# A two-layer decoder: attention heads in two 64-row halves, score and maximum products interleaved

**Profile.** How to read it: one execution, slowest core, us unless ns; L and a number is a source line. 1 busy time by engine, 2 the same in 40 slices (tenths; PEclk the granted TensorE clock), 3 DMA queues, 4 the chain that set the end, 5 groups by cost and what they waited for, 6 DMA issues and landing times. The chain is left out here.

```text
span 836.0 us, 16127 instructions
## 1 busy us (share of the span) xinstructions
PE 692.5 (83%) x5500; PEld 487.1 (58%) x5500; DVE 566.2 (68%) x1257; ACT 406.9 (49%) x848; POOL 419.5 (50%) x522
## 2 busy tenths in 40 slices
PE   7799999999999976999960866767799999777962
PEld 5356566656665565788850535666446665466752
DVE  5577687878888737454536878995477788735643
ACT  5347567767776701655531451101147677635530
POOL 6333433653651234777744439932353552434774
PEclk9579999999999968999985896979779999967986
DMA  6433323644642010111123100001565642010114
GB/s 183 116 91 98 105 86 90 148 103 105 149 107 40 3 51 9 52 55 52 53 76 85 23 2 1 1 0 48 135 157 125 141 118 60 2 51 20 52 55 122
DMA packets 73148, 62.05 MB, mean 74 GB/s; under 512 B 10058, under 2 KB 65034, under 8 KB 72906
## 3 DMA queue, kind: packets, MB, share of 16 engines
q1 hardware_dynamic: 69102, 52.90, 25.6%
q0 software_dynamic: 3968, 8.13, 3.1%
HBM read 34.39 MB, written 26.18 MB: 72 GB/s over the span
## 5 line engine op out<-in xcount | busy, mean ns | idle before, releaser
L624 DVE TENSOR_REDUCE self_cross_mx<-self_cross_maxP 128x2 f32<-128x512 f32 x256 | 163.2, 681 | 57.7 <-PE self_cross_maxP L716 56.8
L553 ACT ACTIVATE self_cross_prob<-self_cross_scoresP 128x512 f32<-128x512 f32 x256 | 139.6, 603 | 42.2 <-PE self_cross_scoresP L738 41.2
L716 PE MATMUL self_cross_maxP<-stackK,stackQ 96*128 96x256 bf16 x512 | 103.9, 287 | 7.2 <-DMA stackK<-part_scratch 3.7
L624 DVE TENSOR_REDUCE relative_mx<-relative_maxP 128x2 f32<-128x512 f32 x128 | 82.4, 684 | 33.7 <-PE relative_maxP L716 33.0
L738 PE MATMUL self_cross_scoresP<-stackQ,stackK 98*128 98x256 bf16 x512 | 97.9, 275 | 4.9 <-DMA stackQ<-self_cross_mparts 4.7
L553 ACT ACTIVATE relative_prob<-relative_scoresP 128x512 f32<-128x512 f32 x128 | 69.8, 599 | 25.5 <-PE relative_scoresP L738 24.9
L436 POOL TENSOR_TENSOR self_cross_parts<-self_cross_qk,self_cross_parts 128x512 bf16<-128x512 f32 x15 | 17.3, 1154 | 118.8 <-ACT self_cross_parts L523 56.6
L1301 POOL DMA_INDIRECT result_rows<-ffn_y,ffn_put x62 | 61.0, 984 | 22.1 <-issue 15.5
L1296 POOL DMA_INDIRECT stackQ<-token_rows,ffn_take x62 | 60.0, 968 | 23.5 <-issue 17.1
L753 PE MATMUL self_cross_outP<-self_cross_prob,Vp 128*32 128x256 f32 x1024 | 69.1, 388 | 1.2 <-ACT self_cross_prob L553 1.1
L1527 DVE TENSOR_TENSOR ffn_hlo<-ffn_hTP,ffn_hhi 128x512 fp32r<-128x512 f32 (+1 forms) x62 | 36.6, 590 | 46.4 <-ACT ffn_hhi L1384 46.4
(11 more groups left out here) (354 smaller groups left out, 1583.7 us busy)
## 6 DMA issues: line engine op xcount, KB each, us to landing
stackQ<-part_scratch SPq DMA_DIRECT2D x48, 192.0 KB, 3.3
part_scratch<-self_cross_parts SPq DMA_DIRECT2D x32, 192.0 KB, 2.4
stackK<-part_scratch SPq DMA_DIRECT2D x32, 192.0 KB, 4.8
part_scratch<-self_cross_parts SPq DMA_DIRECT2D x32, 128.0 KB, 2.3
self_cross_raw<-experts SPq DMA_DIRECT2D x8, 512.0 KB, 3.7
ffn_late<-result_rows SPq DMA_DIRECT2D x12, 256.0 KB, 4.0
part_scratch<-relative_parts SPq DMA_DIRECT2D x16, 192.0 KB, 3.0
relative_raw<-experts SPq DMA_DIRECT2D x8, 384.0 KB, 3.2
```

The costliest lines, as they stand in the source:

```text
L553: act.activation(prob[q % 2][:, m % QUAD, :, :].rearrange("p b c -> p (b c)"), scoresP[m % SBANKS][:, :, :].rearrange("p b c -> p (b c)"), ...
L624: dve.tensor_reduce(mx[v % 2][:, :, k:k + 1], maxP[m % 2][:, :, :], AX.X, ALU.max).then_inc(s_max, 1)
L716: ins = pe.matmul(maxP[m % 2][:, c, :], stackQ[v % STACKS][0:ROWS_MAX, k, c * P:(c + 1) * P], stackK[v % STACKS][0:ROWS_MAX, head_of(v, k) ...
```

**Old kernel.**

| what | before |
|---|---|
| median of 3 runs | 835.14 us (831.54 to 838.38) |
| profiled execution: its own time | 837.76 us |
| profiled execution: its span | 836.0 us |
| mean granted TensorE clock | 0.886 of full speed |
| TensorE busy | 692.5 us (83%) |
| VectorE busy | 566.2 us (68%) |
| ScalarE busy | 406.9 us (49%) |
| GpSimd busy | 419.5 us (50%) |
| `self_cross` maximum products | from 21.5 to 274.4 us |
| `relative` maximum products | from 590.8 to 712.3 us |

**Task.**

```python
x = x + attn0(layernorm(x))         # one K and V head, shared by 16 query heads
x = x + xattn0(layernorm(x), ctx)   # 16 heads, biases on q, k, v and out
x = x + ffn0(layernorm(x))          # top 2 of 8 experts, gelu
x = x + attn1(layernorm(x))         # attention across the batch, with a dynamic convolution
x = x + xattn1(layernorm(x), ctx)   # 16 heads, a bias by relative position
x = x + ffn1(x)                     # nearest of 8 centroids, gated silu
# one head of attn0, xattn0 and xattn1:
scores = q @ k.T / sqrt(8)          # (256, 256)
out = softmax(scores) @ v           # (256, 8)
```

**Modification.** The stacks hold 8 heads in partitions 0 to 63 and 8 heads in partitions 64 to 127, instead of 16 heads in the same 96 or 98 rows. Maxima and scores go through the heads in an order that alternates between the halves, and the scores now follow seven heads behind, so that a maximum product and the score product beside it lie in opposite halves; TensorE issues the four matmuls of the two in turn. There are four stacks instead of three. From pass 3 on GpSimd makes the normed rows. Warming products are put in ahead of the first load, the output weights and the value bias come later, in the new order of heads, the bias product moves to tick 5, and the front of the feed-forward part gets buffers of its own instead of spare stacks, so that the across phase no longer clears two stacks. Steps of `TICK` move by some heads.

```diff
-ROWS_MAX = 96
-ROW_M = 96
-ROWS_ALL = 98
+ROWS_MAX = ROWS_QK + 6
+ROW_M = ROWS_MAX
+ROWS_ALL = ROW_M + 2
+HALF = 64
+HH = H // 2
-STACKS = 3
+STACKS = 4
-SCORES_LAG = 6
+SCORES_LAG = 7
 TICK = (
...
-    (1, "norm", 2, 0),
-    (2, "pv", -2, 2),
+    (0, "ont", -3, 0),
+    (0, "read_ont", -3, 0),
+    (0, "norm", 2, 0),
+    (0, "pv", -2, 1),
+    (3, "out", -3, 0),
+    (3, "read_out", -3, 0),
     (3, "xnt", 2, 0),
+    (3, "pv", -2, 2),
     (3, "load", 1, 0),
     (5, "read_xnt", 2, 0),
-    (7, "qk", 2, 0),
-    (7, "read_qk", 2, 0),
+    (8, "pv", -2, 3),
+    (8, "qk", 2, 0),
+    (8, "read_qk", 2, 0),
+    (8, "ot", -2, 0),
+    (8, "stat", 3, 0),
...
+    (13, "fin", -2, 0),
+    (13, "read_fin", -2, 0),
+    (13, "pv", -1, 0),
+    (13, "v", 2, 0),
+    (14, "read_v", 2, 0),
...
-WARM_THIRD = 64
+WARM_THIRD = 44
+WARM_LOADS = 38
+POOL_NORM = 3
+def head_at(k):
+    return HH * (k % 2) + QUAD * (k // HH) + 2 * (k % QUAD // 2) + k // QUAD % 2
+def max_head_at(k):
+    return HH * (k % 2) + k // 2
+def rows_of(head, count):
+    return slice(HALF * (head // HH), HALF * (head // HH) + count)
...
+                elif kind == "norm" and v >= POOL_NORM:
+                    pool.wait_ge(s_stat, stats(v))
+                    pool.wait_ge(s_newton, NEWTON_STEPS * stats(v))
+                    normalise(pool, v)
...
                 if kind == "warm":
+                    if v == 1:
+                        pe.wait_ge(s_spill, 96)
...
+            def max_half(m, c):
+                v, k = divmod(m, H)
+                h = max_head_at(k)
+                rows = rows_of(h, ROWS_MAX)
+                return pe.matmul(maxP[m % 2][:, c, :], stackQ[v % STACKS][rows, h % HH, c * P:(c + 1) * P],
+                                 stackK[v % STACKS][rows, keys_of(v, h), :], start=True, stop=True)
+            def scores_half(m, c):
+                v, k = divmod(m, H)
+                h = head_at(k)
+                rows = rows_of(h, ROWS_ALL)
+                return pe.matmul(scoresP[m % SBANKS][:, c, :], stackK[v % STACKS][rows, keys_of(v, h), c * P:(c + 1) * P],
+                                 stackQ[v % STACKS][rows, h % HH, :], start=True, stop=True)
...
+                elif kind == "heads":
+                    ahead = H * v + k if v < n else None
+                    behind = H * (v - 1) + k - SCORES_LAG
+                    if not 0 <= behind < H * n:
+                        behind = None
+                    if ahead is not None:
+                        if k < 2:
+                            pe.wait_ge(s_load[k], loaded(v))
+                        if ahead >= 2:
+                            pe.wait_ge(s_max, ahead - 1)
+                        max_half(ahead, 0)
+                    if behind is not None:
+                        if behind % H == 0:
+                            if ahead is not None:
+                                max_half(ahead, 1).then_inc(s_max_mm, 1)
+                            pe.wait_ge(s_mrows, 32 * (behind // H + 1))
+                        if behind >= SBANKS:
+                            pe.wait_ge(s_exp, behind - SBANKS + 1)
+                        scores_half(behind, 0)
+                    if ahead is not None and (behind is None or behind % H):
+                        max_half(ahead, 1).then_inc(s_max_mm, 1)
+                    if behind is not None:
+                        scores_half(behind, 1).then_inc(s_scores, 1)
...
-        yield ([sb(f"stackQ{i}", [P, H, S], BF16) for i in range(STACKS)],
-               [sb(f"stackK{i}", [ROWS_ALL, H, S], BF16) for i in range(STACKS)],
+        yield ([sb(f"stackQ{i}", [P, HH, S], BF16) for i in range(STACKS)],
+               [sb(f"stackK{i}", [P, HH, S], BF16) for i in range(STACKS)],
```

More of the change, by code:

```diff
@@ L140 @@
 DRAIN = (
[L141 to L145, removed]
+    (0, 4, ("fstat", range(0, 6))),
+    (0, 4, ("froot", range(0, 1))),
+    (0, 12, ("fnorm", range(0, 6))),
+    (1, 4, ("fstat", range(6, 7))),
+    (1, 4, ("froot", range(1, 2))),
     (1, 0, ("fscale", range(0, 6))),
@@ L148, with group_at @@
     (1, 1, ("fcopy", range(0, 2))),
[L149 to L152, removed]
-)
+    (1, 4, ("fturn", range(2, 4))),
+    (1, 4, ("fcopy", range(2, 4))),
+    (1, 6, ("fturn", range(4, 6))),
+    (1, 6, ("fcopy", range(4, 6))),
+)
+POOL_NORM = 3
+BO_AT = 5
+LATE_WEIGHTS = (
+    (1, 9, "wo", 0),
+    (2, 9, "wo", 1),
+    (3, 9, "bv", 0),
+    (BO_AT, 1, "bvw", 0),
+    (BO_AT, 4, "bo", 0),
+)
+def head_at(k):
+    return HH * (k % 2) + QUAD * (k // HH) + 2 * (k % QUAD // 2) + k // QUAD % 2
+def group_at(k):
+    return 2 * (k % 2) + k % QUAD // 2
+def max_head_at(k):
+    return HH * (k % 2) + k // 2
+def rows_of(head, count):
+    return slice(HALF * (head // HH), HALF * (head // HH) + count)
 def attention_steps(n):
@@ L180, in attention_steps @@
     add("warm", 0, WARM_THIRD)
+    add("warm", 1, WARM_LOADS)
     for kind in ("load", "weights_in", "fload"):
         add(kind, 0)
-    for t in range(n + 2):
+    for t in range(n + 3):
         for h in range(H):
@@ L192, in attention_steps @@
             for at, kind, dv, k in TICK:
-                if at == h and (kind != "stat" or t + dv >= B):
+                if at + (t == 0 and kind == "norm") == h and (kind != "stat" or t + dv >= B):
                     add(kind, t + dv, k)
@@ L196, in attention_steps @@
                         add("root", t + dv)
+            for dt, at, kind, v in LATE_WEIGHTS:
+                if t == dt and at == h:
+                    out.append((kind, v, 0))
             for dt, at, (kind, units) in DRAIN:
@@ L270, in attention_phase @@
         s_w = sem("s_w")
+        s_wo = [sem(f"s_wo{i}") for i in range(len(layers))]
         s_bvw = sem("s_bvw")
@@ L312, in attention_phase, with keys_of, values_of, loaded @@
         SPLITS = WEIGHT_PIECES * E // n
-        n_w = sum(4 + (4 if i in biased else 0) for i in range(len(layers))) - 4
+        n_w = sum(3 + (2 if i in biased else 0) for i in range(len(layers))) - 3
         def layer(v):
             return layers[v // B]
-        def head_of(v, h):
+        def keys_of(v, h):
+            return 0 if layer(v)["mqa"] else h % HH
+        def values_of(v, h):
             return 0 if layer(v)["mqa"] else h
[L322 to L330, removed]
+        def loaded(v):
+            return 32 * (v + 1)
         def stats(v):
@@ L355, in fill_ones @@
         def fill_ones(eng, done, i, k):
-            rows = stackK[i][ROW_M:ROWS_ALL, :, :].rearrange("p h q -> p (h q)").bitcast(F32)
-            eng.memset(rows, ONES_BF16).then_inc(done, 1)
+            eng.memset(stackK[i][:, :, :].rearrange("p h q -> p (h q)").bitcast(F32), ONES_BF16).then_inc(done, 1)
             eng.wait_ge(done, k + 1)
@@ L381, in load @@
                 elif first_load:
-                    sp.wait_ge(s_zeros, 2 * (v + 1))
+                    sp.wait_ge(s_zeros, v + 1)
+                    sp.wait_ge(s_kones if v < 2 else s_kones2, v % 2 + 1)
                 sp.wait_ge(s_spill, 96 * (v + 1))
                 for half in range(2):
-                    lo = half * H // 2
-                    sp.dma_start(stackQ[v % STACKS][0:ROWS_QK, lo:lo + H // 2, :],
-                                 scratch[v % 2, 0].rearrange("s (d h) q -> (s d) h q", h=H)[:, lo:lo + H // 2, :])\
+                    lo = half * HH
+                    at = half * HALF
+                    sp.dma_start(stackQ[v % STACKS][at:at + ROWS_QK, :, :],
+                                 scratch[v % 2, 0].rearrange("s (d h) q -> (s d) h q", h=H)[:, lo:lo + HH, :])\
                         .then_inc(s_load[half], 16)
[L389 to L396, removed]
+                    nk = 1 if layer(v)["mqa"] else HH
+                    sp.dma_start(stackK[v % STACKS][at:at + ROWS_QK, 0:nk, :],
+                                 scratch[v % 2, 1].rearrange("s (d h) q -> (s d) h q", h=H)[:, lo:lo + nk, :])\
+                        .then_inc(s_load[half], 16)
             for kind, v, k in STEPS:
@@ L417, in _ @@
                     front_load(sp, front)
+                elif kind == "wo" and v < len(layers):
+                    by_place(v, "wo")
+                elif kind == "bv" and biased:
+                    by_place(biased[0], "bv")
                 elif kind == "weights_in" and v % (n // E) == 0:
@@ L439, in cut, with normalise @@
             eng.tensor_tensor(parts[:, 2, :, :], r32[:, :, :], parts[:, 1, :, :], ALU.subtract).then_inc(s_parts, 1)
+        def normalise(eng, v):
+            if v >= 1:
+                eng.wait_ge(s_xnT_mm, v)
+            for c in range(HALVES):
+                j = HALVES * (v % B) + c
+                ins = eng.tensor_scalar(xn[:, c, :], x_all[:, j, :], mv[:, j, 0:1], rstd[:, j:j + 1], ALU.subtract, ALU.mult)
+            ins.then_inc(s_norm, 1)
         @block.gpsimd
@@ L479, in _ @@
                     if v == 1 and first_load:
-                        for i in range(2):
-                            fill_ones(pool, s_kones, i, i)
```

(61 more changed lines are left out.)

90 lines of the change are left out of this document (32 added, 58 removed).

**Outcome.** Slower: a run takes 6.9% more time than it did.

| what | before | after |
|---|---|---|
| median | 834.89 us (4 runs) | 895.04 us (889.27 to 896.96, 4 runs) |
| ratio | | 1.0685, 95% interval 1.0648 to 1.0721 |
| span of the profiled execution | 836.0 us | 894.9 us |
| mean granted TensorE clock | 0.886 | 0.863 |
| TensorE busy | 692.5 us | 676.5 us |

The kernel became 60 us slower, although TensorE and VectorE both have less busy time. The stretches of the table give 35.0 + 7.9 + 12.1 + 3.7 us; with 1.3 us between the phases and a start that is 1.1 us earlier that is the whole difference of the spans, 58.9 us. So 47 us of it were lost inside the passes.

What follows compares the result with a forecast made beforehand. The prediction took TensorE to bound an attention pass, with VectorE close behind. From 835 us it took 55 us for faster passes and 5 us for the clock at the start, giving 775 us, between 752 and 806 us.

Steps and rivals of the forecast that it cites:

- TensorE bound a pass: Attention passes: TensorE, busy 24.88 of 25 us at full clock, bounds a pass of about 15.4 us; VectorE follows.
- Products in opposite halves of the rows: Score and maximum products of a pass: run side by side, halving 7.0 us of pairs, a saving of 3.5 us.
- VectorE's work in a pass: Attention passes: 12.6 us of VectorE work, 12.1 us once the normed rows go to GpSimd.
- the handover of two maximum banks between them: Between TensorE and VectorE in a pass: costs something with both near 12 us, so a pass was taken as 13.0 us.
- GpSimd's normed rows: Normed rows in a pass: moving them to GpSimd takes 0.5 us of work off VectorE.
- The clock at the start: First passes, granted clock 0.50 in 30 to 50 us: products before the first load may hold it up, 5 us gained.
- What was counted as nothing: Full memory fills, later weight loads and the fourth stack: lie beside other work, counted as nothing.
- the expected gain: Attention passes: 2.4 us gained in each of 23 passes, 55 us.
- TensorE's work: Attention passes: TensorE needs 11.9 us a pass once the head products run together.
- its strongest case for a slower kernel: Passes: halves do not run together, array-emptying changes cost 1.4 us a pass; 864 us. Slower by over 1%: chance 0.05.

**Why the prediction was wrong.**

**What it got right.** TensorE bound a pass, with VectorE close behind it. Products in opposite halves of the rows do run together: the four matmuls of a turn take 0.23 us until the next turn's first, where two pairs took 0.44 us before, and with both products of a turn put into the same half the changed kernel took 956.3 us instead of 895.0. VectorE's work in a pass was forecast as 12.1 us; after the change it is busy 67.8 us of 100, in which 5.5 passes run, 12.3 us. (The forecast read its 82.1 us of work in the kernel before as all that was not a wait for maxima; the trace has 81.5 us, which changes nothing.)

**The step that failed.** The prediction said that with both engines near 12 us "the handover of two maximum banks between them costs something", and took 0.9 us, a pass of 13.0 us. It took 18.2 us, with 5.8 us in which VectorE waited for maxima (2.8 us before). The handover was sized for engines that run evenly, and the diff's new order of the steps was not costed at all. It gathers value products, projections and transposes in four blocks of about 1.5 to 2.2 us. TensorE goes through its steps in order and has two banks of maxima, so that in a block VectorE uses up two heads' maxima (0.6 us each) and runs dry; after it TensorE makes two heads at once and stands for VectorE. Faster head products don't shorten either wait.

**The main cause, shown.** With nothing changed but that this work (and the few steps that follow on it) was spread over heads of its own, the kernel took 855.0 us: 40 of the 60 us came back. With the normed rows on VectorE in both, spreading took it from 897.3 to 843.1 us, 54 us. That the two banks make a block cost so much is read from the waits of the trace; the number of banks was not changed in a run.

**GpSimd's normed rows.** The prediction counted 0.5 us a pass as a gain for VectorE. GpSimd needs 1.58 us for what took VectorE 0.58 us, behind other work in its queue. Put back on VectorE alone, they changed nothing (897.3 against 895.0 us), since the blocks were the tighter limit; once the blocks were gone they cost 12 us (855.0 against 843.1 us). The term had the wrong sign, but it is not the cause of the loss.

**The clock at the start.** 5 us were forecast from warming products. With them the granted clock was 1.00 from 20 to 25 us, where it had been 0.57, and the first pass's maxima were done at 39.4 us instead of 43.1, though this counts the bias product that moved away, too. Then the clock was low for longer: it stayed at 0.50 from 30 to 50 us as before, and between 50 and 75 us its mean was 0.70 instead of 0.97. So a gain of at most 3.7 us was there and was lost again.

**What was counted as nothing.** The tails behind the two phases grew by 7.9 and 3.7 us. Behind the first, VectorE's queue has the next phase's rows, which wait 3.94 us for GpSimd, ahead of the last pass's own result; that this order is the reason is read from the trace. The outputs of a pass also stand one tick later. In the spread kernel with VectorE's rows, putting them one tick earlier again shortened the last tail from 131.4 to 123.4 us, that of the kernel before, but made the passes 10.4 us longer, so that the total did not fall (847.3 against 843.1 us).

**Where the expected gain went.** The spread kernel with VectorE's rows (843.1 us) only reaches the time of before. Its passes take 368.8 us in the two phases against 373.9, a gain of 5 us instead of 55, and its two tails take 12.3 us more. Three things eat the gain of a pass:

- TensorE's work fell to 13.3 us and not to 11.9. The head products gave the 3.5 us that were forecast, but projections and transposes between them cost 1.5 us more, about 0.1 us at each change between 64-row products and whole-array work. The prediction had this price in its strongest case for a slower kernel (0.1 us at 14 places, 1.4 us a pass) and not in its sum. It was not what made the changed kernel slow, since the four blocks have few such changes.
- Even where nothing collides, TensorE's waits take 1.4 us of a pass on top of the 13.3, against the 0.9 us that were allowed on top of 12.1. So a pass of the last phase takes 14.7 us, where 15.2 were taken before and 13.0 forecast.
- In the first phase VectorE's two normed tiles take 1.75 us while GpSimd works, and 0.58 us before, and passes take 15.6 us. Moving them to another head brought that to 15.0 us and made the last phase 12 us longer (852.4 us in all).

**What to carry to other kernels.**

When one engine works in order and feeds another through two buffers, long runs of other work between two feeds count, and how many there are, not only the sum of its busy time: compare each with what the two buffers hold. A diff that speeds an engine up and also regroups its queue has to be costed for both; a table of steps is code. An engine that is freed in one place can move a wait to another queue, so read the first wait that appears after each change before believing in the sum. And compare two runs stretch by stretch: a total that stays the same can hide a gain in one stretch and a loss in another.

**What the runs showed of the hardware.**

VectorE's tensor-scalar on two 128x128 tiles took 0.58 us in every steady pass of the kernel before, and 1.75 to 1.91 us in steady passes where GpSimd ran tensor operations at that moment: in the first phase of the kernel with the other work spread and the normed rows on VectorE, and in the last phase, but no longer in the first, when it stood four heads later. VectorE in that spread kernel, and GpSimd there:

```profile
209.02 1.75 DVE L489 TENSOR_SCALAR self_cross_xn<-x_all,self_cross_mv,self_cross_rstd 128x128 f32<-128x128 f32 x2
```

```profile
208.73 0.73 POOL L549 TENSOR_TENSOR x_all<-x_all,self_cross_bo 128x256 f32<-128x256 f32 x1
209.42 1.26 POOL L968 TENSOR_TENSOR experts_down<-self_cross_raw,experts_down 128x512 fp32r<-128x512 f32 x1
```

The Trainium skill, page "SBUF — State Buffer", section "SBUF: two separate sides", says that VectorE and GpSimd share one pair of ports, which a GpSimd instruction, or one of VectorE in a two-port mode or with two SBUF inputs, takes whole, so that the other blocks. The runs agree with it in the size of the step, 1.17 to 1.33 us, about one GpSimd instruction (1.04 to 1.27 us); in which mode the normed rows ran, no run shows. Not every VectorE instruction is slowed: three reductions of maxima at 204.89 us, beside GpSimd's tensor operations, took 1.88 us together, as at 199.47 us, where GpSimd stood.

Changes between products of 56 rows in one half and products of the whole array took TensorE 0.20 to 0.21 us from start to start, where changes from products of 96 or 98 rows took 0.11 us; before the four-strip value products it was 0.20 us and after them 0.31 us in both kernels.

The granted clock was low after single waits of TensorE of 1.24 us (the spread kernel with VectorE's rows), 1.42 us (the same with the rows four heads later, in the last phase) and 1.67 us (the spread kernel with GpSimd's rows). After the last the next five microseconds had a mean of 0.66; after the first, 16 value products that take 1.07 us at the full 2.4 GHz took 1.88 us. In the last phase of the spread kernel with VectorE's rows, where no wait of TensorE was longer than 0.47 us, the clock stayed at 1.00 from 640 to 684 us.
